# Numerator sums moved to an adding DMA, and recurrence steps taken in pairs, in an eight-core convolution-attention and recurrence kernel

### What is the reference?

```python
x = x + L0(_gn(x))   # _gn: group norm, 32 groups
x = x + L1(_gn(x))

def L0(x):
    qkv = depthwise3x3(einsum('bchw,oc->bohw', x, w_qkv))
    q, k, v = split(qkv); q = l2norm(q); k = l2norm(k)      # 4 heads of 24
    attn = softmax(einsum('bhcn,bhdn->bhcd', q, k) * temperature)
    return einsum('bchw,oc->bohw', einsum('bhcd,bhdn->bhcn', attn, v), w_proj)

def step(carry, kv_t):                  # one position of wkv_scan
    p, q, o = carry
    no = maximum(o, u + kt)
    A = exp(o - no); Bw = exp(u + kt - no)
    y = (A * p + Bw * vt) / (A * q + Bw)
    no2 = maximum(w + o, kt)
    A2 = exp(w + o - no2); B2 = exp(kt - no2)
    return (A2 * p + B2 * vt, A2 * q + B2, no2), y

def L1(x):
    k, v, r = (einsum('btc,dc->btd', x, W) for W in (Wk, Wv, Wr))
    x_bi = 0.5 * (wkv_scan(w, u, k, v) + flip(wkv_scan(w, u, flip(k), flip(v))))
    h = layernorm(sigmoid(r) * x_bi) * ln_g + ln_b
    return einsum('btc,dc->btd', h, Wo)
```

### What was edited?

- The numerator sums of all steps but the last of image 1 are made by a DMA that GpSimd issues and that adds `num` to `bonus_v` in SBUF; the VectorE additions and the TensorE matmuls for them are gone. Two semaphores, used in turn, count the landings.
- A dictionary `WIDTH` gives the first step of each group and its number of steps. In image 0 steps 2 to 11 go in five pairs, in image 1 steps 2 to 9 in four. Denominator and numerator scan, bonus term, gain product, denominator sum, reciprocal and division take 1024 columns for a pair. `climb`, its subtraction and ScalarE's `weigh` stay at 512.
- Image 1's running tiles hold four steps and take the place of the convolution's buffers. `gain` and `bonus_v` get four slots.
- The attention matrix is written by one masked operation in place of one for each of four heads. Six matmuls (`pulse`) are added before the second image's attention.
- The sequences of calls on all engines are new.

```diff
-EDGES = {0: 1, 2: 2, PASS: 5, PASS + 2: 6, 2 * PASS: 9, 2 * PASS + 2: 10}
+EDGES = ({0: 1, 2: 2, PASS: 5, PASS + 2: 6, 2 * PASS: 9, 2 * PASS + 2: 10}, {0: 1, PASS: 4, 2 * PASS: 7})
+WIDTH = ({0: 1, 1: 1, 2: 2, 4: 2, 6: 2, 8: 2, 10: 2}, {0: 1, 1: 1, 2: 2, 4: 2, 6: 2, 8: 2, 10: 1, 11: 1})
...
-        top = sb("top", [LANES, 2 * L + 1])
-        num = sb("num", [LANES, 2 * L + 1])
-        den = sb("den", [LANES, 2 * L + 1])
+        top, num, den = ([sb(name, [LANES, 2 * L + 1]), space[:, 0:PASS * L + 1]]
+                         for name, space in (("top", space_a), ("num", space_c), ("den", space_b)))
         rise_space, keep_space = sb("rise_space", [LANES, SLOTS * L]), sb("keep_space", [LANES, SLOTS * L])
         rise, keep = ([space[:, s * L:(s + 1) * L] for s in range(SLOTS)] for space in (rise_space, keep_space))
 
-        gain_space = sb("gain_space", [128, 3 * L])
-        gain = [gain_space[:, s * L:(s + 1) * L] for s in range(3)]
-        bonus_v = [sb(f"bonus_v{s}", [LANES, L]) for s in range(2)]
+        gain = [kv_space[:, PADW * PADW + (V_RING + k) * L:PADW * PADW + (V_RING + k + 1) * L] for k in range(SLOTS)]
+        bonus_space = sb("bonus_space", [LANES, SLOTS * L])
+        bonus_v = [bonus_space[:, k * L:(k + 1) * L] for k in range(SLOTS)]
...
-        def halves(tile, s):
-
-            lo = s % 2 * L
-            return tile[:, lo:lo + L], tile[:, lo + 1:lo + L + 1], tile[:, lo:lo + 1]
+        def halves(tile, n, s, steps=1):
+
+            lo = s % (PASS if n else 2) * L
+            return tile[n][:, lo:lo + steps * L], tile[n][:, lo + 1:lo + steps * L + 1], tile[n][:, lo:lo + 1]
+
+        def slots(space, first, s, steps):
+            return space[:, first + s % SLOTS * L:first + (s % SLOTS + steps) * L]
+
+        def group(n, s):
+
+            return len(WIDTH[0]) * n + sum(first <= s for first in WIDTH[n]) - 1
+
+        def numer_done(engine, n, s):
+
+            g = group(n, s)
+            engine.wait_ge(S[f"numer{g % 2}"], 16 * (g // 2 + 1))
...
+            def add_numerators(n, *steps):
+
+                for s in steps:
+                    steps_in = WIDTH[n][s]
+                    pool.wait_ge(S["num"], count(n, "num", s + steps_in))
+                    pool.wait_ge(S["bonus_v"], count(n, "bonus_v", s + steps_in))
+                    pool.dma_start(slots(bonus_space, 0, s, steps_in), halves(num, n, s, steps_in)[0],
+                                   accum_op=ALU.add).then_inc(S[f"numer{group(n, s) % 2}"], 16)
...
+            add_numerators(0, 0, 1)
             zero_borders(1, 2)
+            add_numerators(0, 2)
             add_taps(1, 1, 0)
+            add_numerators(0, 4)
             zero_borders(1, 3)
-            add_mix(0, *range(8))
+            add_numerators(0, 6, 8, 10)
+            add_numerators(1, 0, 1, 2, 4)
+            add_mix(0, 0, 1, 2)
+            add_numerators(1, 6)
+            add_mix(0, 3, 4)
+            add_numerators(1, 8)
+            add_mix(0, 5, 6)
+            add_numerators(1, 10)
+            add_mix(0, 7)
...
+            def pulse(*units):
+
+                pe.wait_ge(S["qk_sb"], count(1, "qk_sb", 2 * PAIRS))
+                for u in units:
+                    mm(qk_bank[0][:, 0:2 * C], ident_full, w_qk[:, 0, :], start=True, stop=True).then_inc(S["pulsed"], 1)
...
-            def numerator(n, *steps):
-
-                for s in steps:
-                    pe.wait_ge(S["num"], count(n, "num", s + 1))
-                    pe.wait_ge(S["bonus_v"], count(n, "bonus_v", s + 1))
-
-                    if s >= 2:
-                        pe.wait_ge(S["part"], count(n, "part", s - 1))
-                    else:
-                        pe.wait_ge(S["y"], count(n, "y", NC))
-                    acc = numer_bank[s % 2]
-                    mm(acc[:, :], ident_full, bonus_v[s % 2][:, :], start=True, stop=False)
-                    mm(acc[:, :], ident_full, halves(num, s)[0], start=False, stop=True).then_inc(S["numer"], 1)
...
-                    d = rise[s % SLOTS]
-                    act.wait_ge(S["denom"], count(n, "denom", s + 1))
-                    run(d, d, ACT.Ln).then_inc(S["denom_ln"], 1)
-                    act.wait_ge(S["denom_ln"], count(n, "denom_ln", s + 1))
-                    run(d, d, ACT.Exp, scale=-1.0).then_inc(S["inverse"], 1)
+                    steps_in = WIDTH[n][s]
+                    d = slots(rise_space, 0, s, steps_in)
+                    act.wait_ge(S["denom"], count(n, "denom", s + steps_in))
+                    run(d, d, ACT.Ln).then_inc(S["denom_ln"], steps_in)
+                    act.wait_ge(S["denom_ln"], count(n, "denom_ln", s + steps_in))
+                    run(d, d, ACT.Exp, scale=-1.0).then_inc(S["inverse"], steps_in)
...
-                for h in range(HEADS):
-                    rows = slice(32 * h, 32 * h + HD)
-                    TS(attn[rows, h * HD:(h + 1) * HD], probs[n][rows, :], norms[n][rows, HD + 6:HD + 7], None, ALU.mult).then_inc(S["attn"], 1)
+                spread_out = [128, HEADS, HD]
+                each = probs[n][:, :].rearrange("p (h c) -> p h c", h=1).broadcast_to(spread_out)
+                head = own[:, HD:].rearrange("p (h c) -> p h c", c=1).broadcast_to(spread_out)
+                STT(attn[:, :].rearrange("p (h c) -> p h c", h=HEADS), each, norms[n][:, HD + 6:HD + 7], head,
+                    ALU.mult, ALU.mult).then_inc(S["attn"], 1)
...
-                edge, last, hold = tile[:, 0:1], tile[:, 2 * L:2 * L + 1], held[name]
+                end = PASS * L if n else 2 * L
+                edge, last, hold = tile[n][:, 0:1], tile[n][:, end:end + 1], held[name]
...
-                    d, a, b, vals = rise[s % SLOTS], keep[s % SLOTS], gain[s % 3], v_ring[s % V_RING]
-                    _, now, edge = halves(den, s)
-                    dve.wait_ge(S["v_sb"], count(n, "v_sb", s + 1))
-
-                    m, e = (n, s) if s else (0, STEPS)
-                    if s or n:
-                        dve.wait_ge(S["denom"], count(m, "denom", e))
-                    m, e = (n, s - 1) if s >= 2 else (0, STEPS - 1 + s)
-                    if s >= 2 or n:
-                        dve.wait_ge(S["numer"], count(m, "numer", e))
-                    if s % 2 == 0:
+                    steps_in = WIDTH[n][s]
+                    d, a = slots(rise_space, 0, s, steps_in), slots(keep_space, 0, s, steps_in)
+                    vals, b = (slots(kv_space, PADW * PADW + first, s, steps_in) for first in (0, V_RING * L))
+                    _, now, edge = halves(den, n, s, steps_in)
+                    dve.wait_ge(S["v_sb"], count(n, "v_sb", s + steps_in))
+
+                    if s:
+                        dve.wait_ge(S["denom"], count(n, "denom", s))
+                    if s in EDGES[n]:
                         edges(den, "den", lambda to, rows: v.memset(to[rows, :], 0.0), n, s)
-                    dve.wait_ge(S["weighed"], count(n, "weighed", 3 * (s + 1)))
-                    SCAN(now, a, b, edge, ALU.mult, ALU.add).then_inc(S["den"], 1)
-                    STT(bonus_v[s % 2][:, :], d, CAP, vals, ALU.min, ALU.mult).then_inc(S["bonus_v"], 1)
-                    dve.wait_ge(S["den"], count(n, "den", s + 1))
-                    TT(b, b, vals, ALU.mult).then_inc(S["gained"], 1)
+                    dve.wait_ge(S["weighed"], count(n, "weighed", 3 * (s + steps_in)))
+                    SCAN(now, a, b, edge, ALU.mult, ALU.add).then_inc(S["den"], steps_in)
+                    if n and s < SLOTS:
+                        dve.wait_ge(S["part"], count(0, "part", STEPS - SLOTS + s + steps_in))
+                    STT(slots(bonus_space, 0, s, steps_in), d, CAP, vals, ALU.min, ALU.mult).then_inc(S["bonus_v"], steps_in)
+                    dve.wait_ge(S["den"], count(n, "den", s + steps_in))
+                    TT(b, b, vals, ALU.mult).then_inc(S["gained"], steps_in)
 
             def denominator(n, *steps):
                 for s in steps:
-                    d = rise[s % SLOTS]
-                    dve.wait_ge(S["den"], count(n, "den", s + 1))
-                    dve.wait_ge(S["bonus_v"], count(n, "bonus_v", s + 1))
-                    STT(d, d, CAP, halves(den, s)[0], ALU.min, ALU.add).then_inc(S["denom"], 1)
+                    steps_in = WIDTH[n][s]
+                    d = slots(rise_space, 0, s, steps_in)
+                    dve.wait_ge(S["den"], count(n, "den", s + steps_in))
+                    dve.wait_ge(S["bonus_v"], count(n, "bonus_v", s + steps_in))
+                    STT(d, d, CAP, halves(den, n, s, steps_in)[0], ALU.min, ALU.add).then_inc(S["denom"], steps_in)
 
             def value_scan(n, *steps):
 
                 for s in steps:
-                    a, b = keep[s % SLOTS], gain[s % 3]
-                    _, now, edge = halves(num, s)
-
-                    m, e = (n, s) if s else (0, STEPS)
-                    if s or n:
-                        dve.wait_ge(S["numer"], count(m, "numer", e))
-                    if s % 2 == 0:
```

(192 more changed lines are left out.)

727 lines of the change are left out of this document (310 added, 417 removed).

### What did one profiled run look like?

How to read it: one execution, slowest core, us unless ns; L and a number is a source line. 1 busy time by engine, 2 the same in 40 slices (tenths; PEclk the granted TensorE clock), 3 DMA queues, 4 the chain that set the end, 5 groups by cost and what they waited for, 6 DMA issues and landing times. The chain is left out here.

```text
span 350.4 us, 5851 instructions; the slowest of 8 cores (347.9 to 350.4 us)
## 1 busy us (share of the span) xinstructions
PE 331.3 (95%) x2030; PEld 199.8 (57%) x2030; DVE 321.6 (92%) x460; ACT 257.3 (73%) x449; POOL 38.6 (11%) x86
## 2 busy tenths in 40 slices
PE   7999999999999999998999998899999988968994
PEld 7846998786768648756668793332233222212332
DVE  4569999998699999998899999998999988999995
ACT  1079975976675479889496864878898988856774
POOL 9202051030001000000001000000000000000031
PEclk9999998999999999999999999999999999996999
DMA  7998049089400570059301120214411010210265
GB/s 166 227 241 195 3 89 203 1 138 203 84 0 2 90 182 0 3 119 220 105 3 27 28 45 2 30 14 124 81 23 24 0 22 1 47 37 22 30 84 97
DMA packets 9429, 26.40 MB, mean 75 GB/s; under 512 B 2292, under 2 KB 2900, under 8 KB 8824
## 3 DMA queue, kind: packets, MB, share of 16 engines
q1 hardware_dynamic: 6944, 18.53, 21.8%
q0 software_dynamic: 2448, 7.47, 14.4%
q10 hardware_dynamic: 8, 0.02, 0.0%
HBM read 13.37 MB, written 5.90 MB: 55 GB/s over the span
## 5 line engine op out<-in xcount | busy, mean ns | idle before, releaser
L629 PE MATMUL bank<-w_qk,conv_a 128*128 128x192 f32 x288 | 57.4, 335 | 0.0
L629 PE MATMUL bank<-w_qk,conv_b 128*128 128x192 f32 x288 | 55.6, 330 | 0.0
L629 PEld LDWEIGHTS bank<-w_qk,conv_a 128*128 128x128 f32 x288 | 46.9, 189 | 12.1 <-issue 9.8
L629 PEld LDWEIGHTS bank<-w_qk,conv_b 128*128 128x128 f32 x288 | 49.1, 193 | 0.0
L1546 DVE SCALAR_TENSOR_TENSOR v_conv<-mix_space,vec,v_conv 96x2048 f32<-96x2048 f32 x14 | 32.8, 2343 | 0.1
L1546 DVE SCALAR_TENSOR_TENSOR v_conv<-kv_space,vec,v_conv 96x2048 f32<-96x2048 f32 x14 | 32.7, 2338 | 0.0
L1681 DVE TENSOR_TENSOR_SCAN den<-keep_space,den,gain_space 128x512 f32<-128x512 f32 x24 | 30.7, 1278 | 2.1 <-ACT gain_space L1251 1.7
L1655 DVE TENSOR_TENSOR_SCAN top<-derived,top,bank 128x512 f32<-128x512 f32 x24 | 30.7, 1279 | 1.4 <-issue 0.7
L1705 DVE TENSOR_TENSOR_SCAN num<-keep_space,num,gain_space 128x512 f32<-128x512 f32 x24 | 30.7, 1280 | 0.6
L464 POOL DMA_DIRECT2D out_dram<-v_conv x14 | 11.3, 842 | 146.9 <-DVE v_conv L1791 146.9
L1172 ACT ACTIVATE qk_sb<-bank 128x384 f32<-128x384 f32 x32 | 15.6, 488 | 14.8 <-PE bank L629 11.4
(11 more groups left out here) (226 smaller groups left out, 657.8 us busy)
## 6 DMA issues: line engine op xcount, KB each, us to landing
xy<-x_dram SPq DMA_DIRECT2D x8, 384.0 KB, 10.5
out_dram<-v_conv POOLq DMA_DIRECT2D x14, 192.0 KB, 4.0
conv_c<-x_dram SPq DMA_DIRECT2D x12, 128.0 KB, 5.2
v_conv<-ring_space POOLq DMA_DIRECT2D x2, 768.0 KB, 9.1
out_dram<-xy SPq DMA_DIRECT2D x1, 1536.0 KB, 8.0
conv_a<-x_dram SPq DMA_DIRECT2D x8, 144.0 KB, 3.2
conv_b<-x_dram SPq DMA_DIRECT2D x8, 144.0 KB, 4.1
out_dram<-xy SPq DMA_DIRECT2D x1, 1152.0 KB, 6.2
```

The costliest lines, as they stand in the source:

```text
L629: ins = mm(acc, rows, weight, start=(b == 0), stop=(b == 6))
```

### What were the times without the change?

| what | value |
|---|---|
| median of 2 timed executions | 372.56 us (371.34 to 373.79) |
| the profiled execution's own time | 352.19 us |
| its span, slowest core | 350.4 us |
| TensorE matmul busy | 331.3 us (95%) |
| VectorE busy | 321.6 us (92%) |
| ScalarE busy | 257.3 us (73%) |
| GpSimd busy | 38.6 us (11%) |
| software DMA queue | 7.47 MB, 14.4% of 16 engines |
| numerator matmuls of image 1 (L774, L775), 44 from 255 us on | 12.9 + 12.1 us |
| of them in the chain that ended last, at 316.48 us | 2.08 + 1.72 us |

### What did the forecast say?

VectorE was taken to set the end after the second image's convolution. 14 us of VectorE less about 4 under the convolution, plus 4 of the chain, less 3 of waits, gave 11: 372.6 to 361.5 us, range 348 to 370.

### What happened to the run time?

The edit cost 2.9% of the run time.

The new kernel took 366.06 us (median of 11 executions, 363.77 to 408.03); the kernel before took 372.32 us (10 executions, 353.31 to 405.47) on the same chip. The ratio after to before is 1.0286, with a 95% interval of 1.0209 to 1.0363: the change makes the kernel slower. The ratio rests on the two that are left, 353.31 and 358.22 us. In the later runs the kernel before took 352.1 to 352.5 us, and against that 366.06 us is a ratio of some 1.039. The profiled executions took 352.19 us before and 365.1 us after (1.037), with spans of 350.4 and 363.3 us.

What follows compares the result with a forecast made beforehand.

Steps and rivals of the forecast that it cites:

- VectorE loses 14 us: VectorE's whole work: image 0's numerator additions (8.2 us), merged pairs, dropped edge copies and single attention operation remove 14 us.
- The merges: On VectorE, nine pairs of steps merged in six operations each, some 70 ns saved per merge, 3.8 us in all.
- of which about 4 lie under the convolution: About 4 of VectorE's 14 us saved fall under the convolution, which keeps both engines nearly full, and were left uncounted.
- 4 us from the numerator matmuls on the chain: Last third: a removed run of TensorE numerator matmuls (2.08 + 1.72 us) held VectorE up; 4 us gained.
- 3 us of new waits: Charge for numerators waiting on adding DMAs, at the phase changes and where a pair waits longer for ScalarE: 3 us.
- the rival: Image 0's ring of two steps: 14 added DMAs each 1.5 us beyond cover, 20 us lost, 378 us; slower, chance 0.09.

### Why was the prediction wrong?

The prediction was 361.5 us from 372.6, faster by 3%, with a chance of 0.72; the measured ratio is 1.0286 (1.0209 to 1.0363), slower. That 366.06 us lies in the stated range of 348 to 370 is luck and no credit, since the base of 372.6 us stood 20 us above the profiled execution of 352.19 us, from whose rows the whole sum was read. A prediction of minus 11 us ought to have been hung on that. By the spans of the slowest cores in the profiled executions the change costs 12.9 us (350.4 to 363.3).

**The main cause: a late start, and VectorE waiting behind the convolution.** The largest part that one changed order of calls shows by itself is the start of TensorE: 5.8 us, when put alone into the kernel before. The other part is the stretch behind the convolution, 8.7 us longer in the mean of the cores (138.2 to 146.9), and 4.9 us of that came with the new operations alone, in the order of before. The prediction had no term for the first, and for the second it counted work removed as time saved.

**The start, which the prediction left out.** The change sets TensorE's first calls in a new order, with 44 in place of 68 warm-up matmuls ahead of the matmuls that wait for the taps. On the slowest core TensorE then stood idle for 3.7 us, its granted clock dropped to half (1.2 GHz for 2.4) in two stretches, and group norm's and the first projections' matmuls ran partly at that; six of them took 4.93 us in place of 2.18. There the convolution began at 38.57 us, where it had begun at 31.42; in the mean of the cores it began 4.0 us later. Three cores kept the clock and began at 31.7 to 33.3 us, so not all of the delay is the clock. From there on TensorE is full for 179 us and nothing makes up for it. The new start put alone into the kernel before, with nothing else changed, made it 5.8 us slower (358.31 against 352.55 us, ratio 1.0167, interval 1.0134 to 1.0200). With the order of before put back into the new kernel, 366.06 us became 362.59 us, and 361.85 us with the last gates moved as well. The prediction costed only the operations that the change adds and removes, and gave the order of the calls no price.

On the clock, the Trainium skill, "TensorE: Matmul & The Clock Gate", section "What's actually happening", says that the array runs at 1.2 GHz after it was idle and at 2.4 GHz once it has been busy, and that the point of the switch shifts from run to run since the hardware's count isn't tied to the kernel. By that rule an order that leaves gaps loses the clock in some cores and not in others. The trace agrees: with 68 warm-up matmuls ahead of the taps but the rest of the new order, four of eight cores lost it at about 17 us for long, one briefly and three not at all.

**"VectorE loses 14 us": nearly right in size, wrong in place.** VectorE's busy time fell by 11.4 us, 321.6 to 310.2. The merges were forecast at 70 ns apiece, 3.8 us in all. By the lengths of single records they save more: a 1024-column denominator sum takes 1212 ns against twice 675 ns, so 138 ns, and a product of two tiles 1219 ns against twice 683 ns, so 147 ns. The Trainium skill, "VectorE: DVE Perf Modes", section "The TRN2 errata — SBUF-src ops pay a fixed extra latency per instruction", has (N+151)/0.96 ns for an fp32 addition of N columns, by which, as an estimate from that page, a merge saves 157 ns; the lengths of the records agree within 10 ns. But records of operations that follow each other overlap, so the busy time gains less. From start to start two such products took 602 ns each and the merged one 1135 ns, 69 ns less. The new operations with single steps had 312.9 us on VectorE and the new kernel with its pairs 310.2 us, so the 54 merges brought some 2.7 us, 50 ns apiece.

What failed is "of which about 4 lie under the convolution". It is 8.9 of the 11.4 us, as nine of image 0's 12 additions and four of its five pairs stand there (2.6 of the 8.9 lie in the start, on two different cores). TensorE, busy 177.2 of 178.8 us, sets the length of that stage, and it got 1.0 us shorter. After the convolution VectorE's work fell by 2.5 us (129.0 to 126.5) where the sum had 10 us, and that is all that could count.

**"4 us from the numerator matmuls on the chain": VectorE had not waited for them.** From 310 to 330 us, where those matmuls stood on the chain, VectorE was busy for 19.86 of 20 us, and the trace of the kernel before has no wait of VectorE for a numerator matmul. So the 4 us were not there to be gained beside VectorE's own work. In their place came new waits. After the convolution VectorE's idle time rose from 8.9 to 19.4 us: 0.5 to 4.8 in the attention, 4.7 to 7.2 in the recurrence, 3.8 to 7.4 in the tail. The kernel with the new operations, single steps, and the order of before has 8.7 us less on VectorE, 13.2 us less on TensorE and a start as before, and took 355.88 us (ratio to the kernel before 1.0107, 1.0074 to 1.0141). Removing the work did not shorten the chain even there. TensorE, emptier, ran two windows of the last third at a clock of 0.88 and 0.69 where it had 1.00 and 0.91; a group of twelve matmuls took 8.91 us for 5.67 on the slowest core and 7.2 to 7.4 us on the others, and VectorE waited up to 3 us for a product behind them.

In the new order the clock matters only where it falls early. With 49 matmuls added in TensorE's gaps it rose from 0.82 to 1.00 and from 0.58 to 0.83, and the stage from the first maximum scan to the end stayed at 119.7 us: VectorE is full in those windows. But with the start of before put back, one core fell to half clock some 10 us earlier in the recurrence than another, and for longer. There VectorE waited 5.21 us for a key product, against 0.55 us on a core that had a clock of 0.86 there, and the stage took 123.5 us in place of 118.2.

**"3 us of new waits" for the adding DMA: too much, as was the rival.** The forecast's strongest way to a slower kernel was landings that stand 1.5 us beyond their cover, 378 us. VectorE waited for a landing once, for 1.2 us. The adding transfers of 512 KB landed in 5.0 us (image 0) and 6.0 us (image 1), plain ones in 4.6 to 6.9 us. With all sums on VectorE the new kernel took 383.01 us: within this order the DMA is worth 17 us against that. The slower kernel was thus forecast for the wrong reason with a chance of 0.09.

**What adds up, and what stays open.** Of the 12.9 us the new start alone gave 5.0 (a span of 355.4), the new operations in the order of before 3.5 (353.9). That leaves 4.4 us for the rest of the new order with its pairs, of which by stage means 1.6 us lie in the attention (25.6 to 27.2) and 2.2 us after it (117.5 to 119.7). The ratios say the same: 1.0167 times 1.0107 is 1.0276, and against the 1.039 of 366.06 us over some 352.3 us about 1.1% is left, 4 us. The ratio of 1.0286 would leave nothing, but its base is the mean of 353.31 and 358.22 us. Two guesses at the rest found no gain: steps 8 and 9 of image 1 taken singly, with the first gates earlier, made that stage 3 us longer (122.7 us), and gating the last chunks together moved it by 0.7 us. Which call of the new order holds VectorE up, and which of the new operations costs the 3.5 us, was not isolated.

### What carries over to other kernels?

Read the reordered calls of a change as closely as its operations, above all at the start of the program: where one full engine sets the time of what follows, as TensorE did for 179 us here, a delay ahead of it is time lost. Put each saving into its stage before adding up; microseconds saved on an engine under a stage that another engine fills were worth nothing here (6.2 us of VectorE for 1.0 us of the stage). Before a piece of work on the chain is counted as a gain of its own, look whether the engine that sets the time ever waited for it. And take the base of an absolute forecast from the same executions as its rows, here 352 and not 372 us.

### What was not expected of the hardware?

- Whether a core keeps TensorE's clock at the start can differ between cores of one execution that run the same instructions: with the warm-up moved ahead of the taps three cores kept 2.4 GHz, one lost it briefly, and four fell to 1.2 GHz for longer, which set their convolutions' starts 7 us apart (29.7 to 30.4 against 37.2 to 37.6 us). With the order of before put back into the new kernel seven cores kept it and one did not. The slowest core sets the metric, so an order that is nearly good enough is worth little.
- With work taken off TensorE its clock for what remained was lower: 13.2 us less busy time, and twelve matmuls that took 5.67 us took 7.2 to 8.9.
- The same fall of the clock costs nothing or several us by where it comes: nothing from 75 us behind image 1's first maximum scan on, where VectorE was full, and a wait of 5.21 us in place of 0.55 where it came up to 20 us earlier.
- An adding DMA within SBUF landed in 5.0 and 6.0 us at 512 KB, plain ones in 4.6 to 6.9 us, and it took 0.86 us of GpSimd to issue. Its danger is GpSimd's own order: one addition held behind two border clearings was issued 9 us late, stopped VectorE for 6.6 us and lengthened the convolution by 9 us.
